# Loading a chunk of x in two halves of its line, and taking the power of the variance of eight groups first, in a two-layer group-norm and convolution kernel

## The edit

Each load of a chunk of x becomes two loads, of the first and of the second two rows of its line, with 32 instead of 16 expected of its semaphore. The group statistics are kept for 8 groups rather than for 16 channels; the power is taken of 8 columns, and then, in a second instruction behind a semaphore of its own, of the partition's own column. VectorE sums the votes of the two channels of a group before the power comes in.

```diff
+HALVES = 2 * 16
 def load_x(b, i, odd):
-    act.wait_ge(x_in[i % RING], 16 * (b * (KC // RING) + (i // RING + 1)))
+    act.wait_ge(x_in[i % RING], HALVES * (b * (KC // RING) + (i // RING + 1)))
     act.sem_inc(load_turn, 1)
     c = chunk_of(i)
-    act.dma_start(xs[:, slot_of(c, odd), :], x[b, c]).then_inc(x_in[i % RING], 16)
+    for at in (slice(0, 2 * WP), slice(2 * WP, G * WP)):
+        act.dma_start(xs[:, slot_of(c, odd), at], x[b, c][:, at]).then_inc(x_in[i % RING], 16)
...
 def inverse_std(b):
     pool.wait_ge(var_ready, b + 1)
-    nc.gpsimd.tensor_tensor(rstd[:], var[:], minus_half[:], ALU.pow).then_inc(rstd_ready, 1)
+    nc.gpsimd.tensor_tensor(rstd[:], var[:], minus_half[:, 0:GROUPS], ALU.pow).then_inc(rstd_ready, 1)
+    pool.wait_ge(own_var_ready, b + 1)
+    nc.gpsimd.tensor_tensor(own_rstd[:], own_var[:], minus_half[:, 0:1], ALU.pow).then_inc(own_rstd_ready, 1)
...
 def group_means(b):
     pe.wait_ge(stats_ready, b + 1)
-    nc.tensor.matmul(means_at.rearrange("p (k c) -> p k c", k=3)[:, :, 0:C], ones, spread[:], start=True, stop=True)
-    nc.tensor.matmul(means_at[:, C:2 * (C + 1):C + 1], avg_group, st[:], start=True, stop=True).then_inc(groups_ready, 1)
+    nc.tensor.matmul(means_at[:, 0:2 * C], ones, spread[:], start=True, stop=True)
+    nc.tensor.matmul(means_at[:, 2 * C:2 * C + 2], avg_group, st[:], start=True, stop=True).then_inc(groups_ready, 1)
...
 def variance(b, base):
     dve.wait_ge(groups_ready, b + 1)
-    link(nc.vector.tensor_copy(gs[:, 0:3 * (C + 1) - 1], means_at[:, 0:3 * (C + 1) - 1]), base)
+    link(nc.vector.tensor_copy(gs[:], means_at), base)
     link(nc.vector.tensor_tensor(mean_square[:], group_mean, group_mean, ALU.mult), base)
     nc.vector.scalar_tensor_tensor(out=var[:], in0=group_square, scalar=EPS, in1=mean_square[:],
                                    op0=ALU.add, op1=ALU.subtract).then_inc(var_ready, 1)
-    link(nc.vector.tensor_tensor(off_mean[:], channel_mean, gs[:, 0:C], ALU.subtract), base)
+    link(nc.vector.tensor_tensor(own_mean_square[:], own_mean, own_mean, ALU.mult), base)
+    nc.vector.scalar_tensor_tensor(out=own_var[:], in0=own_square, scalar=EPS, in1=own_mean_square[:],
+                                   op0=ALU.add, op1=ALU.subtract).then_inc(own_var_ready, 1)
+    link(nc.vector.tensor_tensor(off_mean[:].rearrange("p (g c) -> p g c", c=2), ..., ALU.subtract), base)
     link(nc.vector.tensor_tensor(votes[:], fcw[:], off_mean[:, None, :].to_broadcast([P, E, C]), ALU.mult), base)
+    link(nc.vector.tensor_reduce(out=group_votes[:], in_=votes[:].rearrange("p e (g c) -> p e g c", c=2), axis=AX,
+                                 op=ALU.add), base)
...
 def logits(b, base):
     dve.wait_ge(rstd_ready, b + 1)
-    link(nc.vector.tensor_tensor(ballots[:, :, 0:C], votes[:], rstd[:, None, 0:C].to_broadcast([P, E, C]), ALU.mult), base)
+    link(nc.vector.tensor_tensor(ballots[:, :, 0:GROUPS], group_votes[:], rstd[:, None, :].to_broadcast([P, E, GROUPS]),
+                                 ALU.mult), base)
...
 def routing(b, odd, base):
     dve.wait_ge(exp_ready, b + 1)
     link(nc.vector.reciprocal(inv_sum[:], esum[:]), base)
-    link(nc.vector.tensor_scalar(route[:], expo[:], inv_sum[:], own_rstd, ALU.mult, ALU.mult), base)
+    dve.wait_ge(own_rstd_ready, b + 1)
+    link(nc.vector.tensor_scalar(route[:], expo[:], inv_sum[:], own_rstd[:], ALU.mult, ALU.mult), base)
```

More of the change, by code:

```diff
@@ L6 @@
 B, C, H, W = 16, 16, 512, 512
+GROUPS = 8
 E = 3
@@ L35 @@
 SETUP_LINKS = 3
-IMAGE_LINKS = 23
+IMAGE_LINKS = 25
 def conv_preact_pair(nc, x, ends, w_experts, fc, columns, w_int8, consts, out):
@@ L78, in conv_preact_pair @@
         no_row = sb("no_row", [P, WP], bf16)
-        cst = sb("cst", [P, 5 * P + TAPS + 3 * C])
+        cst = sb("cst", [P, 5 * P + TAPS + 2 * C])
         avg_group, ones, ident, avg_four, repeat = (cst[:, i * P:(i + 1) * P] for i in range(5))
         centre = cst[:, 5 * P:5 * P + TAPS]
-        place_of = cst[:, 5 * P + TAPS:].rearrange("p (k c) -> p k c", k=3)
+        place_of = cst[:, 5 * P + TAPS:]
         fcw = sb("fcw", [P, E, C])
@@ L88, in conv_preact_pair @@
         ones_row = sb("ones_row", [1, P])
-        minus_half = sb("minus_half", [P, C + 1])
+        minus_half = sb("minus_half", [P, B])
         half_power = sb("half_power", [P, B])
@@ L96, in conv_preact_pair @@
         st_early, st_late, st = (sb(name, [P, 2]) for name in ("st_early", "st_late", "st"))
[L97 to L105, removed]
+        spread = sb("spread", [P, 2 * C])
+        gs = sb("gs", [P, 2 * C + 2])
+        group_mean, channel_mean, group_square = gs[:, 0:GROUPS], gs[:, GROUPS:GROUPS + C], gs[:, GROUPS + C:2 * C]
+        own_mean, own_square = gs[:, 2 * C:2 * C + 1], gs[:, 2 * C + 1:2 * C + 2]
+        mean_square = sb("mean_square", [P, GROUPS])
+        var = sb("var", [P, GROUPS])
+        rstd = sb("rstd", [P, GROUPS])
+        own_mean_square = sb("own_mean_square", [P, 1])
+        own_var = sb("own_var", [P, 1])
+        own_rstd = sb("own_rstd", [P, 1])
         off_mean = sb("off_mean", [P, C])
         votes = sb("votes", [P, E, C])
-        ballots = sb("ballots", [P, E, C + 1])
+        group_votes = sb("group_votes", [P, E, GROUPS])
+        ballots = sb("ballots", [P, E, GROUPS + 1])
         logit = sb("logit", [P, E])
@@ L145, in conv_preact_pair @@
         small_odd, small_even = acc[:, 2 * CW - W:2 * CW], acc[:, CW - W:CW]
-        means_at = small_odd[:, 0:3 * (C + 1)]
+        means_at = small_odd[:, 0:2 * C + 2]
         ysums_at = small_even[0:T, 64:67]
@@ L168, in conv_preact_pair @@
         rstd_ready = sem("rstd_ready")
+        own_var_ready = sem("own_var_ready")
+        own_rstd_ready = sem("own_rstd_ready")
         logit_top = sem("logit_top")
@@ L210, in load_x @@
                 def load_x(b, i, odd):
-                    sp.wait_ge(x_in[i % RING], 16 * (b * (KC // RING) + (i // RING + 1)))
+                    sp.wait_ge(x_in[i % RING], HALVES * (b * (KC // RING) + (i // RING + 1)))
                     c = chunk_of(i)
-                    sp.dma_start(xs[:, slot_of(c, odd), :], x[b, c]).then_inc(x_in[i % RING], 16)
+                    for at in (slice(0, 2 * WP), slice(2 * WP, G * WP)):
+                        sp.dma_start(xs[:, slot_of(c, odd), at], x[b, c][:, at]).then_inc(x_in[i % RING], 16)
                 def load_ends(b, odd):
@@ L219, in _ @@
                 for u in range(RING):
-                    sp.sem_inc(x_in[u], 16)
+                    sp.sem_inc(x_in[u], HALVES)
                 for e in range(2):
@@ L370, in _ @@
                 pool.wait_ge(var_ready, B + 1)
-                nc.gpsimd.tensor_tensor(rstd1[:], var1[:], minus_half[:, 0:B], ALU.pow).then_inc(rstd_ready, 1)
+                nc.gpsimd.tensor_tensor(rstd1[:], var1[:], minus_half[:], ALU.pow).then_inc(rstd_ready, 1)
             @block.scalar
@@ L621, in statistics @@
                 def statistics(b, i, odd):
-                    dve.wait_ge(x_in[i % RING], 16 * (b * (KC // RING) + (i // RING + 2)))
+                    dve.wait_ge(x_in[i % RING], HALVES * (b * (KC // RING) + (i // RING + 2)))
                     rows = rows_of(chunk_of(i), odd)
@@ L646, in late_means @@
                                                         op0=ALU.mult, op1=ALU.add), base)
-                    nc.vector.tensor_scalar(spread[:, 0:3:2, :], place_of[:, 0:3:2, :], st[:, 0:1], None, ALU.mult)
-                    nc.vector.tensor_scalar(spread[:, 1, :], place_of[:, 1, :], st[:, 1:2], None, ALU.mult).then_inc(stats_ready, 1)
+                    nc.vector.tensor_scalar(spread[:, 0:GROUPS + C], place_of[:, 0:GROUPS + C], st[:, 0:1], None, ALU.mult)
+                    nc.vector.tensor_scalar(spread[:, GROUPS + C:], place_of[:, GROUPS + C:], st[:, 1:2], None, ALU.mult).then_inc(stats_ready, 1)
                 def variance(b, base):
                     dve.wait_ge(groups_ready, b + 1)
-                    link(nc.vector.tensor_copy(gs[:, 0:3 * (C + 1) - 1], means_at[:, 0:3 * (C + 1) - 1]), base)
+                    link(nc.vector.tensor_copy(gs[:], means_at), base)
                     link(nc.vector.tensor_tensor(mean_square[:], group_mean, group_mean, ALU.mult), base)
@@ L655, in variance @@
                                                    op0=ALU.add, op1=ALU.subtract).then_inc(var_ready, 1)
-                    link(nc.vector.tensor_tensor(off_mean[:], channel_mean, gs[:, 0:C], ALU.subtract), base)
+                    link(nc.vector.tensor_tensor(own_mean_square[:], own_mean, own_mean, ALU.mult), base)
+                    nc.vector.scalar_tensor_tensor(out=own_var[:], in0=own_square, scalar=EPS, in1=own_mean_square[:],
+                                                   op0=ALU.add, op1=ALU.subtract).then_inc(own_var_ready, 1)
+                    link(nc.vector.tensor_tensor(off_mean[:].rearrange("p (g c) -> p g c", c=2),
+                                                 channel_mean.rearrange("p (g c) -> p g c", c=2),
```

(11 more changed lines are left out.)

## The computation

```python
x = x + conv_mixed(group_norm(x))   # 3x3, reflect padding, kernels mixed from 3 experts
x = x + conv_int8(group_norm(x))    # 3x3, zero padding, input quantised to 8 bits
# x is 16 x 16 x 512 x 512 f32; group_norm: 8 groups of 2 channels, eps 1e-5
# conv_mixed: pooled = v.mean(axis=(2, 3))
#             routing = softmax(pooled @ fc_w.T + fc_b)       # 3 experts, per image
#             kernels = einsum('bn,noihw->boihw', routing, w_experts)
```

## The kernel as it stood

| what | value |
|---|---|
| time, median of 3 runs | 3385.12 us (3371.47 to 3389.68) |
| profiled execution: time / span | 3384.18 / 3382.4 us |
| PE busy | 2899.7 us (86%) |
| DVE busy | 2553.1 us (75%) |
| ACT busy | 1573.5 us (47%) |
| POOL busy | 133.5 us (4%) |
| loads of x issued by ACT | 236, 1028 KB each, 7.8 us median to landing |
| 60 to 1870 us | PE busy 1624.01 us, DMA share 0.87, 281 GB/s |

### Its profile

The page is one execution under the profiler, slowest core; times in us unless marked ns, Lnnn a source line. Parts: engine busy times, 40 slices in busy tenths (PEclk is TensorE's granted clock), DMA queues, the critical chain, the costliest instruction groups (busy, mean ns, idle before and its releaser), DMA issues.

```text
span 3382.4 us, 109952 instructions
## 1 busy us (share of the span) xinstructions
PE 2899.7 (86%) x46406; PEld 1082.2 (32%) x46406; DVE 2553.1 (75%) x2775; ACT 1573.5 (47%) x1057; POOL 133.5 (4%) x438
## 2 busy tenths in 40 slices
PE   2898898998998989989898968888888888888887
PEld 1333333333333333333333323332232323223222
DVE  7676676766766666765776349999888898888888
ACT  1555554555554555545455644443333333333332
POOL 1000000000000000000000000000000000000000
PEclk9999999999999999999999989999999999999999
DMA  8898898988888888988888858999999999999998
GB/s 306 281 301 279 274 304 266 302 302 269 288 296 262 292 289 276 297 264 287 273 294 270 269 196 329 425 423 399 373 386 385 380 385 382 383 384 380 386 379 334
DMA packets 194926, 1086.68 MB, mean 321 GB/s; under 512 B 29264, under 2 KB 29264, under 8 KB 96208
## 3 DMA queue, kind: packets, MB, share of 16 engines
q1 hardware_dynamic: 159408, 828.65, 67.6%
q10 hardware_dynamic: 35104, 252.13, 21.9%
HBM read 543.79 MB, written 536.87 MB: 319 GB/s over the span
## 4 chain that ended last, share of the span: by engine, by line
issue 52%; DMA 17%; PE 14%; DVE 9%; POOL 3%; ACT 3%; SPq 1%; DVEq 0%; POOLq 0%; ACTq 0%
DMA xs<-mid 16%; PE acc L582 5%; DVE xs L822 4%; PE acc L486 4%; DVE y L807 3%; PE acc L468 3%; ACT y L434 2%; POOL rstd L313 1%; PE acc L597 1%; PE acc L587 1%; POOL diff L308 1%; DMA xs<-in_x 1%; DVE bn L625 1%; SPq L276 1%; DVE xs L809 0%
## 5 line engine op out<-in xcount | busy, mean ns | idle before, releaser
L486 PE MATMUL acc<-xs,w 32*32 32x512 f32 x24480 | 950.5, 603 | 90.9 <-PE acc L486 50.2
L625 DVE BATCH_NORM_STATS2 bn<-xs 128x6 f32<-128x512 f32 x1024 | 630.5, 680 | 486.8 <-DMA xs<-in_x 484.4
L434 ACT ACTIVATE y<-xs,q_bias,q_scale 128x2048 f32 x256 | 536.0, 2094 | 842.3 <-DMA xs<-mid 696.9
L582 PE MATMUL acc<-xs,w 128*128 128x512 bf16 x3072 | 767.1, 402 | 146.9 <-DVE xs L822 138.1
L396 ACT ACTIVATE y<-acc,y_bias 128x2048 f32<-128x2048 f32 x256 | 502.2, 1962 | 793.5 <-issue 632.6
L468 PE MATMUL acc<-xs,w 64*32 64x512 f32 x12192 | 766.1, 609 | 34.5 <-issue 33.8
L822 DVE SCALAR_TENSOR_TENSOR xs<-acc,out_scale,xs 128x1024 f32 (+1 forms) x512 | 642.3, 1279 | 70.1 <-PE acc L597 67.8
L699 DVE TENSOR_REDUCE maxs<-squared 128x2048 f32 (+1 forms) x256 | 581.6, 2272 | 85.8 <-ACT squared L401 81.1
L486 PEld LDWEIGHTS acc<-xs,w 32*32 32x32 f32 x24480 | 397.3, 103 | 616.9 <-issue 546.8
L401 ACT ACTIVATE squared<-y,minus_mean 128x2048 f32<-128x2048 f32 x256 | 512.6, 2002 | 33.6 <-ACT y L396 8.8
L582 PEld LDWEIGHTS acc<-xs,w 128*128 128x128 bf16 x3072 | 291.6, 102 | 618.1 <-issue 322.0
(11 more groups left out here) (91 smaller groups left out, 429.8 us busy)
## 6 DMA issues: line engine op xcount, KB each, us to landing
xs<-mid SPq DMA_DIRECT2D x256, 1024.0 KB, 14.3
out<-xs SPq DMA_DIRECT2D x256, 1024.0 KB, 12.4
xs<-in_x ACTq DMA_DIRECT2D x236, 1028.0 KB, 7.8
mid<-y SPq DMA_DIRECT2D x256, 512.0 KB, 5.7
mid<-y SPq DMA_DIRECT2D x256, 256.0 KB
mid<-y SPq DMA_DIRECT2D x512, 128.0 KB
xs<-in_x SPq DMA_DIRECT2D x20, 1028.0 KB, 10.4
ends_x<-in_ends ACTq DMA_DIRECT2D x14, 257.0 KB, 10.3
```

The lines of the kernel that those rows point to most:

```text
L434: nc.scalar.activation(y[:, u % 2, :], xs[:, j * RING + u, 0:CW], ACT.Identity, scale=q_scale[:, bass.ds(b, 1)], bias=q_bias[:, bass.ds(b, ...
L486: made = nc.tensor.matmul(acc[quadrant(2 - 2 * (q // 2) + (h ^ t % 2)), at:at + W], w32[quadrant(r), odd, (3 + dx) * T:(4 + dx) * T], rows ...
L582: nc.tensor.matmul(acc[:, at(a)], w8[:, tap:tap + P], far(a)[:, dx:dx + W], start=(dx == 0), stop=(dx == 2))
L625: last = nc.vector.bn_stats(bn[:, odd, i * G + a, :], rows[:, a, 1:W + 1])
```

## Forecast, written ahead of the run

TensorE was taken to set the pace up to 1900 us, so the change counted only at three short waits between images. 16 to 20 us less and 26 more left about 5 more in 3385: 3390 us, between 3368 and 3412.

## On the chip

The kernel now needs 1.7% more time.

The changed kernel takes 3436.39 us, median of four runs (3430.3 to 3462.0), against 3384.78 us before: 52 us more. The ratio of the means is 1.0173, 95% interval 1.0114 to 1.0232, which is 59 us by the means (the run of 3462.0 us weighs in them). It is slower, and the time lies above the predicted range.

What follows compares the result with a forecast made beforehand.

Steps and rivals of the forecast that it cites:

- The power of eight columns instead of 17: At the seams, power takes about 1.45 us instead of 3.06; logits start 1.4 us earlier, 16 us less, 20 at most.
- Four issues take about 2 us: On ScalarE, issuing a pair's four loads takes about 2 us against 1.02 for two; each odd eviction comes 1 us later.
- Inside an image TensorE doesn't need the eviction so soon: Within an image, between seams, the later odd eviction was expected not to matter to TensorE; no time was added for it.
- The two waits at a seam: TensorE's waits on the odd eviction: group means 15 us more over 15 images, centres 8 us more in half of them.
- Smaller packets may let loads land later: Loads of x in packets of half the size may delay an image's last statistics: 3 us more.
- The way to a faster result: Extra issues hide in waits for late statistics, only the shorter power counts: 3368 us; faster by over 0.5% given 0.15.
- The sum: Whole kernel: 16 to 20 us less and 26 more, said to leave about 5 us more in 3385.

## Looking back

### Why the prediction was wrong

The forecast was 3390 us, between 3368 and 3412; 3436 us were measured.

The main cause of the measured outcome: the chunks are worked on in pairs, an even and an odd one. ScalarE issues the loads of a pair ahead of the eviction of the pair's odd chunk from PSUM, and four issues hold that eviction back 1.8 us longer than two (3.10 against 1.30 us a pair on average). TensorE needs the evicted half of PSUM about 5.3 us after the pair's end, in every pair and not at the seams between images alone, and its waits for evictions went from 20.6 to 119.3 us. Runs showed it from four sides. With whole loads and the rest of the change kept the kernel took 3373 us. With half-size packets from one issue a chunk it took 3365 us. With whole loads and 1.7 us of useless ScalarE work ahead of the eviction, which then came 2.3 us later, it took 3440 us. With the halves kept and the eviction put ahead of the issues it took 3397 us. The kernel before took 3385 to 3389 us.

Point by point:

- **The power of eight columns instead of 17 takes about 1.45 us, the logits start 1.4 us earlier, 16 to 20 us less.** Nearly right. The power took 1.65 us, and VectorE's three added operations ran beside it rather than ahead of the logits, so the logits did start 1.4 us earlier (1.69 us after the power's start in the median, 3.09 before). TensorE's wait for the weights at the seams fell from 13.7 to 0.9 us, and the kernel with the regrouping alone is 16 us faster than the one before (3373 against 3389 us).
- **Four issues take about 2 us, so each odd eviction comes 1 us later.** Mis-sized. The 1.02 us of one seam's two issues was doubled, as if issues cost the same each. The average pair took 1.30 us before already, and 3.10 us after: in a group of four the second issue alone takes 1.07 us in the median. The eviction came 1.8 us later.
- **Inside an image TensorE doesn't need the eviction so soon.** This step failed, and costs the most; the prediction put nothing there. TensorE's waits in front of the odd chunks, none before, came to 54.6 us in 52 places. Before the change the odd matmuls started 1.66 us after the eviction's end in the median, and much closer in some pairs. The two errors go together: by those slacks a delay of 1.0 us would have cost about 7 us inside the images, one of 1.8 us costs about 40 (estimates).
- **The two waits at a seam: 15 us more for the group means, 8 for the centres.** The mechanism was right, the first term too small. They grew by 35.8 us (12.0 to 47.8) and by 8.3 us (8.6 to 16.9). The first follows the issues' true length, 3.18 us in the seam shown against 1.02. That the second came out to the number is luck in part: it was worked out with a delay of 1 us, and the delay was 1.8.
- **Smaller packets may let loads land later, 3 us more.** Not seen. TensorE's wait for the last statistics fell from 3.8 to 0.9 us, as it now waits for the eviction there anyway, and smaller packets from one issue left the kernel at 3365 us.
- **The way to a faster result, extra issues hidden behind late statistics.** It didn't happen: that wait was 3.8 us in all before, too little to hide anything behind.
- **The sum.** 16 to 20 us less and 26 more leave 6 to 10 us more, and not "about 5"; the slip is small against the 46 us by which the forecast was off.

The sum of the terms as measured in the waits, 54.6 + 35.8 + 8.3 for later evictions less 14.3 for the weights, is 84 us. What offset part of it, 26.7 us, is that other waits of TensorE shrank: those without a releaser in the trace, 100.5 to 76.7 us, and those for the statistics. That leaves 58 us. TensorE was busy for 12 us less, phase one became 45 us longer and the rest of the kernel 6 us, 51 us between the two profiled executions. The granted clock fell along with the waits, from 0.98 to 0.97 in phase one; its share in the loss wasn't separated from theirs.

Keeping the halves but evicting first leaves 24 us of the 63 unrecovered (3397 against 3373 us with whole loads), with no wait for an eviction left. Waits for late statistics and for the weights, at the seams, are 15 us longer there than with whole loads, as the loads now start later. Waits without a releaser are 21 us longer; why wasn't found out, nor how much of the 24 us comes from the halves themselves, as no run put the eviction first with whole loads.

### What to carry to other kernels

ScalarE issued transfers ahead of its own work here, and paid for each issue with a later start of that work. Before adding issues, take from the timeline the slack between the end of that work and the moment its consumer begins, in the ordinary step of the loop and not only where a wait already shows: here it was 1.5 us in the pair shown and as much in the median, no wait list named it, and 1.8 us overran it. Take the distribution over the loop's steps, as the closest steps begin to wait first. Where smaller pieces are wanted of a transfer, one issue a chunk with a shaped access pattern (and the source laid out in memory to match) cost 1.47 us a pair; twice the issues cost 3.10.

### What the runs showed of the hardware that wasn't expected

- The time to issue isn't proportional to the number of issues. A single one takes 0.35 us at the median in both kernels, but two in a row take 1.30 us on average and four take 3.10 us, the longest single one 2.38 us. When the four were issued behind the eviction they took 2.44 us. What holds the long ones up wasn't tried. Issues of SyncE don't hold them up: none ran during any of the 128 issues over 0.6 us in the changed kernel's trace.
- A load of 64 partitions with the full 8224-byte line cost the DMA engines 1139 us for 252 MB, against 773 us for loads of 128 partitions with half the line, and the kernel took 3725 us. The cut through the line costs the engines little (22.5% of 3434 us against 21.9% of 3382, 773 against 741 us), the cut through the partitions much.
- Packets of 4112 bytes from one issue landed sooner than packets of 8224, 5.6 us after the issue instead of 7.8 (medians), though the time of the kernel didn't follow beyond what the intervals can tell: 0.9930 (0.9904 to 0.9957) against 0.9959 (0.9937 to 0.9981) with whole lines.
